# Moving half of three attention tiles' exponentials, and one normalisation, from VectorE to ScalarE in an eight-core decoder layer

## The chip, the cores and the metric

The kernel runs on the eight cores of one Trainium2 chip. Each core works alone on its own sixteen of the 128 sequences, with a copy of all weights; the cores exchange nothing. The metric is the device time of one execution in microseconds, set by the slowest core. A core has five engines with a queue each: TensorE (PE, matmuls), VectorE (DVE), ScalarE (ACT), GpSimd (POOL) and SyncE (SP, which here only issues DMAs). Each engine runs its own instructions in order, and waits on semaphores for the others.

## The reference

Inputs are `x` and a context, both 128 x 64 x 128 (sequences, positions, channels), and a mask over the 64 context positions. One decoder layer is computed:

```
x = layernorm(x + mamba(x))                 # 256 channels, 16 states, causal conv of 4 taps
x = layernorm(x + attention(x, context))    # 16 heads of 8 channels, softmax over 64 positions
x = layernorm(x + tanh(x W1 W2 W3 + b))
```

In the first line `mamba` projects to 512 columns, runs a convolution and SiLU, then a recurrence `state = exp(dt A) state + dt B h` along the 64 positions for each of 256 channels and 16 states, reduces the states with `C`, gates and projects back. In the second line each head's scores have the row maximum subtracted ahead of the exponential, and the sum of the exponentials divides the product with the values.

## The kernel before, in words

A core's sixteen sequences are two groups of eight, so a group has 512 rows (sequence and position), which are four tiles of 128 rows for everything that has rows on the partitions.

**The recurrence** takes 32 steps `s`, 16 for each group: step 0 to 15 are group 0, 16 to 31 are group 1. In a step, ScalarE writes exp(dt A) for two blocks of channels to PSUM (`exp_da`, line 733, two instructions of 128x504), GpSimd forms dt B h for the next step (`dbu_of`, line 1283, 128x1024, three buffers), and VectorE runs two scans (line 1020, 128x512 each). The states are then multiplied by C: on GpSimd for the steps in `POOL_C` (line 1291), on VectorE for the others (line 1028). TensorE sums the products over the states (`add_y`, line 682). The wait of a scan is for both inputs; `dbu_of(s)` waits until scan `s - 3` has read its buffer.

**The rest of group 0** is spread over the steps 16 to 31, while group 1's recurrence runs. Each engine has a list by step (`pieces(s)` on VectorE and ScalarE, `WORK[s]` on TensorE), which is carried out after that step's own instructions. For group 0:
- Step 18 and 19: VectorE takes mean and variance of the output projection (`statistics`), GpSimd raises the variance to -1/2 (`deviation`), VectorE writes `x1`, the normalised rows, in four instructions (`sum_normalised`, line 1057).
- Step 20 and 21: TensorE transposes `x1` (`x1tr`, line 444), ScalarE copies the transpose (`x1T`), TensorE multiplies by the query weights (`qT`, line 601), ScalarE copies that.
- Step 22, 24, 26, 28: the scores of tile 0 to 3 (`sc0` to `sc3`). TensorE writes the mask (line 608) and the products of queries and keys (line 617) to the banks 4 and 5, eight heads in each. VectorE's `less_maxima` takes the maxima of sixteen heads (line 1087, 128x1024) and writes scores less maxima to SBUF (line 1089, 128x1024), which frees the two banks for the next tile. All four tiles use the same two banks.
- Step 23, 25, 27, 29: ScalarE's `exp_probs` takes the exponential of a tile in SBUF (line 799, 128x1024). TensorE then transposes the probabilities (`pt0` and `pt1` for tile 0, line 624) and multiplies by the values (`pv0`); ScalarE copies the transposes at step 24, 26, 28, 30 (`copy_probs`).
- Step 25, 27, 29, and after the steps: VectorE divides by the sums (`divide`).

TensorE's order at an odd step puts the scores of the next tile ahead of the transposes of this one. Before some pieces it runs a few products of zeros (`KEEP_WARM`, line 484, 128x512 bf16), whose results nothing reads. Group 1's attention follows after step 31 with nothing beside it.

SyncE stores nothing in these steps but loads: the spread copies of dt, u, B, C, and the keys of group 1 (`load_keys(1)`), which wait until `sc3` of group 0 is done.

The wait for a bank is `released(engine, tile, group)`: it waits until the reader of that tile has counted up the bank's semaphore.

Of the kernel before, what the change touches and what calls it, by code (L numbers as in the profile page):

```python
# [6 lines left out]
def decoder_layer(nc, t, out_dram):  # L7
# [4 lines left out]
    B, S, D = t["x"].shape  # L12
    P = 128
# [10 lines left out]
    H = 16  # L24
# [32 lines left out]
    def copies(pair):  # L57
# [30 lines left out]
        20: [("x1tr", 0, 5), ("qT", 0, 4)],  # L88
        21: [("ffw", 0, 7)],
# [24 lines left out]
    def tiles_in(part):  # L114
# [1 line left out]

    END = max(WORK) + 1

    KEEP_WARM = {("raw0", 0): ("raw0", 0, 1), ("sc1", 0): ("pt0", 0, 3), ("pv0", 0): ("pv0", 0, 3), ("pv1", 0): ("pv1", 0, 3), ("pv2", 0): ("pv2", 0, 3),
                 ("pv3", 0): ("pv3", 0, 4), ("wob", 1): ("wob", 1, 1), ("x2trb", 1): ("x2trb", 1, 2)}  # L120

    BEGUN = {("pt6", 0): ((1, "outpa"), (1, "outpb")), ("wob", 1): ((1, "ffna"),), ("x2trb", 1): ((1, "ffnb"),)}
# [19 lines left out]
    with ctx:  # L142
# [3 lines left out]
        def sem(name):  # L146
            return ctx.enter_context(nc.semaphore(name))
# [105 lines left out]
            sem("conv_tanh"), sem("tg_ready"), sem("exp_ready"), sem("c_ready"), sem("pr_ready"))  # L253
        acc_ready, tapped, h_ready, c_early = sem("acc_ready"), sem("tapped"), sem("h_ready"), sem("c_early")
        hb_ready, x1_biased, x2_ready, f_ready = sem("hb_ready"), sem("x1_biased"), sem("x2_ready"), sem("f_ready")
        less_half, shift_ready, y_gated = sem("less_half"), sem("shift_ready"), sem("y_gated")
        softplus_step = [sem(f"softplus_half{c}_step") for c in range(NH2)]

# [27 lines left out]
        def probs_t(g, j):  # L286

            return prT[:, j % 3, :] if g < G - 1 else dt_rep[:, j, :]

        def by_half(g, i):  # L290

            return (g, i) == (G - 1, NP - 1)
# [137 lines left out]
        def _(pe):  # L430
# [45 lines left out]
            def work(name, g):  # L476
# [142 lines left out]
                    last.then_inc(work_ready, 1)  # L619
                if kind == "pt":  # L620

                    pe.wait_ge(pr_ready, g * NP + c // 2 + 1 + (by_half(g, c // 2) and c % 2))
                    for i in range(NP):
                        last = nc.tensor.transpose(bank[:, i * P:(i + 1) * P], probs(g, c // 2)[:, c % 2, i * P:(i + 1) * P],  # L624
                                                   ident[:, :])
                    last.then_inc(work_ready, 1)
# [80 lines left out]
        def _(act):  # L707
# [9 lines left out]
            def copy(name, g, dst, func=ACT.Copy, **kw):  # L717
# [2 lines left out]
                    src = src[:, 0:dst.shape[1] * dst.shape[2]].rearrange("p (i d) -> p i d", i=dst.shape[1])  # L720
                read_out(A(dst, src[:, 0:dst.shape[1]] if len(dst.shape) == 2 else src, func, **kw), name, g)  # L721

            def exp_da(s):

                g, n = divmod(s, STEPS)
                half, q, first = step_of(n)
                if n % HALF < 2 or EARLY <= s < 2 * EARLY:
                    if s >= EARLY:
                        act.wait_ge(dt_loaded[half * 2 + n % 2], (g + 1) * 2 * 16)
                for c in range(2):  # L730
                    wait(act, scanned, (s - 1) * 2 + c + 1)
                    src = held(f"dtrep{2 * s + c}", 0) if s < EARLY else dt_rep[:, first + c, :]
                    A(da[:, c, :].rearrange("p (b s) -> p b s", b=NB)[:, :, 1:],  # L733
                      src.rearrange("p (b s) -> p b s", b=NB)[:, :, 1:], ACT.Exp,
                      scale=a_rep[:, first + c, q:q + 1]).then_inc(exp_ready, 1)

            def copy_c(pair):

# [49 lines left out]
            def exp_probs(g, i):  # L788

                if by_half(g, i):  # L790
                    for half in range(2):
                        if half == 0:
                            act.wait_ge(less_half, 1)
                        else:
                            released(act, f"sc{i}", g)
                        A(probs(g, i)[:, half, :], probs(g, i)[:, half, :], ACT.Exp).then_inc(pr_ready, 1)
                    return
                released(act, f"sc{i}", g)
                A(probs(g, i), probs(g, i), ACT.Exp).then_inc(pr_ready, 1)

# [22 lines left out]
            def pieces(s):  # L823

                if s == 0:
                    copy("hrep3", 0, dbu[:, 1, R:2 * R])
                if s == 1:
                    for turn in range(3):
                        softplus(0, 1, turn)
                    nc.scalar.preload_act_table_set("exp_and_others")  # L830
                if s in (4, 5):
                    tanh_conv(1, s - 4)
                if s == 7:
                    nc.scalar.preload_act_table_set("natural_log_exp_and_others")
                if s == 8:
                    copy("ssp", 1, ssp[0:SSP, 1, :])
                if s in (9, 10):
                    softplus(1, 0, s - 9)
                    softplus(1, 1, s - 9)
                if s == 10:  # L840
                    softplus(1, 0, 2)
                if s == 11:
                    softplus(1, 1, 2)
                if s == 19:
                    nc.scalar.preload_act_table_set("exp_and_others")
                if s == 11:
                    act.wait_ge(consts_in, N_CONSTS * 16)
                    A(bq[:, :], bq[:, :], ACT.Copy, scale=QSCALE).then_inc(act_const, 1)
                    copy("wtr", 0, wT[:, :, :])
                    copy("ctr", 0, ctxT[:, :])  # L850
                if s == 13:
                    keys(0)
                if s == 14:
                    values(0)
                    copy("ctr", 1, ctxT[:, :])
                if s == 16:
                    values(1)
                    copy("ftr", 0, fT)
                if s == 18:
                    copy("faux", 0, f_aux)  # L860
                if s == 20:
                    copy("x1tr", 0, x1T[:, :])
                if s == 21:
                    act.wait_ge(act_const, ACT_CONSTS)
                    query(0)
                if s == 23:
                    copy("ffw", 0, w_ffn[:, :])
                    keys(1)
                if s in (23, 25, 27, 29):
                    exp_probs(0, (s - 23) // 2)  # L870
                if s in (24, 26, 28, 30):
                    copy_probs(0, (s - 24) // 2)

# [61 lines left out]
        def _(dve):  # L935
# [140 lines left out]
            def less_maxima(g, i, halves=(slice(0, 2),)):  # L1076

                dve.wait_ge(work_ready, ready(f"sc{i}", g))
                bank = bank_of(f"sc{i}", g)
                if g == 0 and i >= 2:  # L1080

                    dve.wait_ge(work_ready, ready(f"pt{2 * (i - 2) + 1}", g))
                for turn, half in enumerate(halves):
                    src = ps[:, bank:bank + 2, :].rearrange("p c (h s) -> p c h s", s=S)[:, half]
                    dst = probs(g, i).rearrange("p c (h s) -> p c h s", s=S)[:, half]
                    top = nmax[:, i % 2, half.start * HP:half.stop * HP].rearrange("p (c h) -> p c h", h=HP)
                    V.tensor_reduce(top, src, AX.X, ALU.max, negate=True).then_inc(max_ready, 1)  # L1087
                    dve.wait_ge(max_ready, g * NP + i + 1 + turn)
                    last = V.tensor_tensor(dst, src, top.unsqueeze(3).to_broadcast([P, half.stop - half.start, HP, S]), ALU.add)  # L1089
                    if turn < len(halves) - 1:  # L1090
                        last.then_inc(less_half, 1)
                read_out(last, f"sc{i}", g)
# [31 lines left out]
            def pieces(s):  # L1124
                if s == 2:
                    step_sizes(0, 1)
                if s in (5, 6):
                    silu_conv(s - 5)
                if s == 10:
                    gate_y(0, 0)  # L1130
                    step_sizes(1, 0)
                if s == 11:
                    step_sizes(1, 1)
                if s == 20:
                    output_bias()
                if s == 17:
                    gate_y(0, 1)
                if s == 19:
                    sum_normalised(0, 0, "outp", x1[:, 0, :, :])
                if s == 18:  # L1140
                    statistics(0, rows("outp", 0))
                if s in (22, 24, 26, 28):
                    less_maxima(0, (s - 22) // 2)
                if s in (25, 27, 29):
                    divide(0, (s - 25) // 2)
                if s == 25:
                    gate_y(1, 0)
# [245 lines left out]
```

## Time and profile before

| | |
|---|---|
| median of 3 runs | 194.44 us (192.18 to 195.09) |
| the profiled execution | 194.12 us |
| its span, on the slowest core (core 3) | 192.4 us |
| spans of the eight cores | 186.5, 187.1, 191.1, 192.4, 190.1, 189.7, 188.0, 185.3 us |
| their mean granted TensorE clock | 0.892, 0.892, 0.766, 0.774, 0.785, 0.777, 0.893, 0.900 |
| busy: PE, DVE, ACT, POOL | 154.3 (80%), 157.2 (82%), 104.9 (55%), 134.9 (70%) us |
| idle of ACT ahead of its exponentials (line 733) | 23.1 us in all, 22.4 of it for the scan |

The profile shows one execution on its slowest core; the profiled execution's time exceeds its span by 1.7 us, which lie around the first and the last instruction. The busy shares are means over the whole execution, and stages differ: the steps 16 to 31 fill the time from about 88 to 146 us on core 3. In the timeline a row begins with start and duration in microseconds, then the engine (PEld is TensorE's weight load), the line, the operation, what it writes and reads with shapes, how many instructions of that kind follow each other there, and in brackets the engine's idle time ahead of them and what ended it. Instructions that follow each other overlap by about a tenth of a microsecond, so the next start comes a little before the end that the duration gives.

### The profile page before, as it was taken

The page shows a single profiled execution, that of the slowest core. Times are in us where ns is not written, and L with a number is a line of the kernel's source. Part 1 is how long each engine was busy: PE and PEld are TensorE (multiplying, and loading weights), DVE is VectorE, ACT ScalarE, POOL GpSimd, SP SyncE. Part 2 cuts the span into 40 slices and gives each one's busy share as a digit, 9 for nine tenths or more (in the row PEclk, how much of TensorE's full clock was granted, in tenths as well). Part 3 has the DMA queues.
Part 4 walks back from the last instruction along what each step waited for, and adds up shares of the span by engine and source line. Part 5 has one row for each costly group of instructions (what it writes and reads, how often), then busy time and mean ns, then how long its engine had stood idle before and what let it go on. Part 6 is the DMA issues. An engine that isn't in the chain of part 4 may idle for free.

```text
span 192.4 us, 3297 instructions; the slowest of 8 cores (185.3 to 192.4 us)
## 1 busy us (share of the span) xinstructions
PE 154.3 (80%) x844; PEld 67.6 (35%) x844; DVE 157.2 (82%) x256; ACT 104.9 (55%) x169; POOL 134.9 (70%) x81
## 2 busy tenths in 40 slices
PE   6988999998569298667918998999986699998630
PEld 2535343322013114033602234335542542697320
DVE  6196479899899999899699999999987659836572
ACT  3674365755388857875626659376650213852331
POOL 7772044489999999999799999999964246001431
PEclk9996788888867658676765788888888858889965
DMA  4810479989862079821699100000110000000003
GB/s 105 213 28 14 111 135 214 183 252 209 179 148 77 2 151 231 232 73 23 228 192 208 33 2 0 0 3 10 22 24 4 2 0 0 3 3 0 0 2 111
DMA packets 15872, 16.49 MB, mean 86 GB/s; under 512 B 4839, under 2 KB 9646, under 8 KB 15854
## 3 DMA queue, kind: packets, MB, share of 16 engines
q1 hardware_dynamic: 15572, 16.26, 35.3%
q8 instruction: 7, 0.11, 0.3%
q14 instruction: 11, 0.09, 0.2%
q10 hardware_dynamic: 282, 0.02, 0.1%
HBM read 6.71 MB, written 0.66 MB: 38 GB/s over the span
## 4 chain that ended last, share of the span: by engine, by line
PE 23%; POOL 23%; issue 20%; DVE 19%; DMA 6%; SPq 3%; ACT 3%; DVEq 1%; POOLq 1%; ACTq 0%
POOL dbu L1283 14%; POOL st L1291 7%; DVE st L1020 5%; PE ps L624 4%; SPq L320 3%; DMA dt_rep<-dt 3%; DMA u_rep<-u 3%; PE ps L617 3%; DVE stats L1044 2%; DVE prT L972 2%; PE ps L682 2%; PE ps L690 2%; PE ps L635 2%; POOL u L1299 2%; DVE st L1028 2%
## 5 line engine op out<-in xcount | busy, mean ns | idle before, releaser
L1020 DVE TENSOR_TENSOR_SCAN st<-ps,dbu 128x512 f32<-128x512 f32 x64 | 74.8, 1209 | 4.0 <-POOL dbu L1283 1.8
L1283 POOL TENSOR_TENSOR dbu<-u_rep,b_rep 128x1024 f32<-128x1024 f32 x30 | 70.3, 2363 | 5.3 <-DVE st L1020 2.7
L733 ACT ACTIVATE ps<-dt_rep,a_rep 128x504 f32<-128x504 f32 x60 | 40.5, 683 | 23.1 <-DVE st L1020 22.4
L682 PE MATMUL ps<-st,ysel 128*32 128x512 f32 (+1 forms) x130 | 32.5, 775 | 7.2 <-POOL st L1291 6.1
L1291 POOL TENSOR_TENSOR st<-st,c_rep 128x1024 f32<-128x1024 f32 x14 | 33.0, 2360 | 1.7 <-DVE st L1020 1.6
L1324 POOL TENSOR_TENSOR rstd<-var_eps,minus_half 128x2 f32<-128x2 f32 (+1 forms) x9 | 7.3, 807 | 31.3 <-DVE var_eps L1050 31.3
L1028 DVE TENSOR_TENSOR st<-st,ps 128x1024 f32<-128x1024 f32 x17 | 20.3, 1196 | 0.0
L682 PEld LDWEIGHTS ps<-st,ysel 128*32 128x32 f32 x130 | 4.5, 119 | 27.8 <-issue 27.6
L1087 DVE TENSOR_REDUCE nmax<-ps 128x16 f32<-128x1024 f32 (+1 forms) x9 | 9.8, 1093 | 2.1 <-PE ps L617 2.1
L617 PE MATMUL ps<-k_bd,qT 64*64 64x512 f32 x64 | 10.6, 737 | 0.0
L1330 POOL TENSOR_TENSOR dbu<-dbu,b_rep 128x512 f32<-128x512 f32 x2 | 2.5, 1266 | 10.9 <-ACT dbu L721 10.9
L546 PE MATMUL ps<-h,w_x 128*96 128x512 f32 x8 | 5.5, 777 | 4.9 <-DVE h L981 3.9
L742 ACT ACTIVATE ps<-c_rep 128x512 f32<-128x512 f32 x14 | 8.3, 590 | 1.7 <-DVE st L1028 1.7
L529 PE MATMUL ps<-xTp,w_conv 128*128 128x512 f32 x16 | 9.0, 713 | 0.0
L665 PE MATMUL ps<-h,skip 128*128 128x512 f32 x8 | 5.8, 821 | 3.6 <-DVE yg L1036 3.6
L721 ACT ACTIVATE prT<-ps 128x512 f32<-128x512 f32 x8 | 4.6, 597 | 6.7 <-PE ps L624 6.6
L484 PE MATMUL ps<-warm 128*128 128x512 bf16 x20 | 6.6, 434 | 0.9 <-ACT prT L721 0.9
L444 PE MATMUL ps<-ident,x 128*128 128x128 f32 x12 | 2.9, 369 | 5.1 <-DVE x L1057 5.1
L972 DVE SCALAR_TENSOR_TENSOR prT<-ps,vec,prT 128x488 f32<-128x488 f32 (+2 forms) x6 | 4.3, 732 | 2.7 <-ACT prT L751 2.3
L608 PE MATMUL ps<-maskneg,identb 128*128 128x512 bf16 x16 | 5.9, 460 | 0.5 <-DVE u_rep L1089 0.5
L466 PEld LDWEIGHTS ps<-w_out,yg 128*128 128x128 f32 x32 | 5.4, 244 | 2.4 <-issue 2.3
L624 PE MATMUL ps<-ident,pr 128*128 128x128 f32 x32 | 5.2, 311 | 1.1 <-DVE att L1100 1.1
(170 smaller groups left out, 273.2 us busy)
## 6 DMA issues: line engine op xcount, KB each, us to landing
dt_rep<-dt SPq DMA_DIRECT2D x16, 256.0 KB, 4.6
u_rep<-u SPq DMA_DIRECT2D x16, 256.0 KB, 5.1
c_rep<-bc_rows SPq DMA_DIRECT2D x8, 256.0 KB, 4.8
b_rep<-bc_rows SPq DMA_DIRECT2D x7, 256.0 KB, 3.4
x_in<-in_x_dram SPq DMA_DIRECT2D x2, 256.0 KB, 4.6
w_conv<-in_L_attn_conv_w_dram SPq DMA_DIRECT2D x1, 512.0 KB
ctx_in<-in_ctx_dram SPq DMA_DIRECT2D x2, 256.0 KB, 3.4
k_bd<-kT SPq DMA_DIRECT2D x32, 16.0 KB
```

The source lines that it names most:

```text
L529: last = mm(bank, w_conv[:, tap, c * P:(c + 1) * P], xTp[:, g, :, tap:tap + S], start=False, stop=tap == KC - 1)
L617: last = mm(banks[half][b * S:(b + 1) * S, :], qT[heads, (2 * c + b) * S:(2 * c + b + 1) * S], k_bd[heads, 2 * c + b, :, :], start=False, ...
L624: last = nc.tensor.transpose(bank[:, i * P:(i + 1) * P], probs(g, c // 2)[:, c % 2, i * P:(i + 1) * P], ident[:, :])
L682: last = mm(ps[j * C32:(j + 1) * C32, Y_BANK, cols], ysel[:, :], st[:, states(s), c * R + cols.start:c * R + cols.stop], start=False, stop ...
L733: A(da[:, c, :].rearrange("p (b s) -> p b s", b=NB)[:, :, 1:], src.rearrange("p (b s) -> p b s", b=NB)[:, :, 1:], ACT.Exp, scale=a_rep[:, ...
L742: A(ps[:, C_BANK, :], c_rep[:, q, :], ACT.Copy).then_inc(c_ready, 1)
L972: ins = V.scalar_tensor_tensor(acc[:, :, back:], raw[:, :, 0:S - back], vec[:, c, tap:tap + 1], acc[:, :, back:], ALU.mult, ALU.add)
L1020: V.tensor_tensor_scan(st[:, states(s), c * R:(c + 1) * R], da[:, c, :], dbu[:, s % NDB, c * R:(c + 1) * R], 0.0, ALU.mult, ALU.add).then_ ...
L1028: V.tensor_tensor(both, both, ps[:, C_BANK, :].unsqueeze(1).to_broadcast([P, 2, R]), ALU.mult).then_inc(cs_ready, 1)
L1087: V.tensor_reduce(top, src, AX.X, ALU.max, negate=True).then_inc(max_ready, 1)
L1283: Q.tensor_tensor(dbu[:, s % NDB, :].rearrange("p (c r) -> p c r", c=2), u_rep[:, first:first + 2, :], b_rep[:, q, :].unsqueeze(1).to_broa ...
L1291: Q.tensor_tensor(both, both, c_rep[:, q, :].unsqueeze(1).to_broadcast([P, 2, R]), ALU.mult).then_inc(cs_pool, 1)
```

## The change

For the tiles 0, 1 and 2 of group 0 VectorE still takes all sixteen maxima, but writes scores less maxima for the first eight heads only (128x512). The other eight heads' exponentials are taken by ScalarE directly from PSUM, one instruction of 128x64 for each head with minus the maximum as bias: three of them at step 23, 25, 27, ahead of the exponential of the first half (128x512); two between the two `exp_da` of the next step; three after these. The scores' banks are free after the last of them, no longer after VectorE's subtraction. On TensorE the scores of the next tile come after the two transposes, the second of which waits for the last head; the three products of zeros ahead of `sc1` are gone. Tile 3 and group 1 are as before.

`x1` of group 0 is written by ScalarE at step 20 (four instructions with a bias and a scale for each partition); at step 19 VectorE computes the bias (`shift`, 128x4) in place of the four instructions.

```diff
-        23: [("sc1", 0, 4), ("pt0", 0, 6), ("pt1", 0, 7), ("pv0", 0, 6)],
-        25: [("y0", 1, 3), ("sc2", 0, 4), ("pt2", 0, 7), ("pt3", 0, 6), ("pv1", 0, 7)],
-        27: [("sc3", 0, 4), ("pt4", 0, 6), ("pt5", 0, 7), ("pv2", 0, 6)],
+        23: [("pt0", 0, 6), ("pt1", 0, 7), ("sc1", 0, 4), ("pv0", 0, 6)],
+        25: [("y0", 1, 3), ("pt2", 0, 7), ("pt3", 0, 6), ("sc2", 0, 4), ("pv1", 0, 7)],
+        27: [("pt4", 0, 6), ("pt5", 0, 7), ("sc3", 0, 4), ("pv2", 0, 6)],
...
-    KEEP_WARM = {("raw0", 0): ("raw0", 0, 1), ("sc1", 0): ("pt0", 0, 3), ("pv0", 0): ("pv0", 0, 3), ...
+    KEEP_WARM = {("raw0", 0): ("raw0", 0, 1), ("pv0", 0): ("pv0", 0, 3), ...
...
+        def by_head(g, i):
+            return g == 0 and i < NP - 1
...
                 if kind == "pt":
-                    pe.wait_ge(pr_ready, g * NP + c // 2 + 1 + (by_half(g, c // 2) and c % 2))
+                    if by_head(g, c // 2) and c % 2 == 1:
+                        released(pe, f"sc{c // 2}", 0)
+                    else:
+                        pe.wait_ge(pr_ready, g * NP + c // 2 + 1 + (by_half(g, c // 2) and c % 2))
...
+            def exp_heads(i, first, last):
+                for head in range(first, last):
+                    j = head - HP
+                    ins = A(pr[:, i % 2, 1, j * S:(j + 1) * S], ps[:, bank_of(f"sc{i}", 0) + 1, j * S:(j + 1) * S], ACT.Exp,
+                            bias=nmax[:, i % 2, head:head + 1])
+                if last == H:
+                    read_out(ins, f"sc{i}", 0)
...
             def exp_da(s):
...
+                    if c == 0 and s in (24, 26, 28):
+                        exp_heads((s - 24) // 2, HP + 3, HP + 5)
...
             def exp_probs(g, i):
...
+                if by_head(g, i):
+                    act.wait_ge(max_ready, i + 1)
+                    if i >= 2:
+                        act.wait_ge(work_ready, ready(f"pt{2 * (i - 2) + 1}", g))
+                    exp_heads(i, HP, HP + 3)
+                    act.wait_ge(first_less, i + 1)
+                    A(pr[:, i % 2, 0, :], pr[:, i % 2, 0, :], ACT.Exp).then_inc(pr_ready, 1)
+                    return
...
+                if s == 20:
+                    act.wait_ge(x1_shift, 1)
+                    for i in range(NP):
+                        last = A(x1[:, 0, i, :], held("outp", 0)[:, i * D:(i + 1) * D], ACT.Identity, bias=shift[:, i:i + 1],
+                                 scale=rstd[:, 0, i:i + 1])
+                    read_out(last, "outp", 0)
...
+                if s in (24, 26, 28):
+                    exp_heads((s - 24) // 2, HP + 5, H)
...
             def less_maxima(g, i, halves=(slice(0, 2),)):
...
+                    if by_head(g, i):
+                        V.tensor_tensor(dst[:, 0], src[:, 0], top[:, 0].unsqueeze(2).to_broadcast([P, HP, S]), ALU.add
+                                        ).then_inc(first_less, 1)
+                        return
...
                 if s == 19:
-                    sum_normalised(0, 0, "outp", x1[:, 0, :, :])
+                    dve.wait_ge(rstd_ready[0], 1)
+                    V.scalar_tensor_tensor(shift[:, :], mv[:, 0, :, 0], -1.0, rstd[:, 0, :], ALU.mult, ALU.mult).then_inc(x1_shift, 1)
```

## Rows read from the trace of the kernel before

**Rows 1.** The chain that ended last, its shares of the span by line.

```profile
by line: issue 19.7%; POOL dbu L1283 13.8%; POOL st L1291 6.7%; DVE st L1020 5.1%; PE ps L624 3.5%; SPq L320 3.2%; DMA dt_rep<-dt 2.9%; DMA u_rep<-u 2.8%; PE ps L617 2.7%; DVE stats L1044 2.5%; DVE prT L972 2.0%; PE ps L682 1.9%; PE ps L690
```

**Rows 2.** Timeline of GpSimd on core 3, steps 19 to 30.

```profile
96.94 4.66 POOL L1283 TENSOR_TENSOR dbu<-u_rep,b_rep 128x1024 f32<-128x1024 f32 x2
...
115.42 2.35 POOL L1283 TENSOR_TENSOR dbu<-u_rep,b_rep 128x1024 f32<-128x1024 f32 x1
...
138.72 2.35 POOL L1291 TENSOR_TENSOR st<-st,c_rep 128x1024 f32<-128x1024 f32 x1
```

**Rows 3.** Timeline of VectorE on core 3, steps 19 to 28.

```profile
99.16 1.36 DVE L1057 TENSOR_SCALAR x<-ps,mv,rstd 128x128 f32<-128x128 f32 x4
...
103.30 2.34 DVE L1020 TENSOR_TENSOR_SCAN st<-ps,dbu 128x512 f32<-128x512 f32 x2 [0.35 <-ACT ps L733]
...
110.22 1.23 DVE L1089 TENSOR_TENSOR pr<-ps,nmax 128x1024 f32<-128x1024 f32 x1
111.36 4.56 DVE L1020 TENSOR_TENSOR_SCAN st<-ps,dbu 128x512 f32<-128x512 f32 x4
115.83 1.20 DVE L1087 TENSOR_REDUCE nmax<-ps 128x16 f32<-128x1024 f32 x1
...
118.28 2.33 DVE L1020 TENSOR_TENSOR_SCAN st<-ps,dbu 128x512 f32<-128x512 f32 x2
...
125.09 1.20 DVE L1087 TENSOR_REDUCE nmax<-ps 128x16 f32<-128x1024 f32 x1
...
127.53 2.33 DVE L1020 TENSOR_TENSOR_SCAN st<-ps,dbu 128x512 f32<-128x512 f32 x2
...
133.74 1.20 DVE L1087 TENSOR_REDUCE nmax<-ps 128x16 f32<-128x1024 f32 x1
```

**Rows 4.** Groups of VectorE by shape: busy us, mean ns of one; then idle.

```profile
L1089 DVE TENSOR_TENSOR u_rep<-ps,nmax 128x512 f32<-128x512 f32 x2 | 1.4, 692 | 0.2
```

**Rows 5.** Timeline of core 3 at the output of group 0, which the last step normalises.

```profile
186.59 0.15 DVE L1242 SCALAR_TENSOR_TENSOR shift<-mv,rstd 128x4 f32<-128x4 f32 x1
...
186.84 1.65 ACT L931 ACTIVATE ctx_in<-f,shift,rstd 128x128 f32<-128x128 f32 x4 [0.44 <-DVE shift L1242]
```

**Rows 6.** Timeline of TensorE on core 3, steps 20 to 23.

```profile
100.77 1.09 PE L444 MATMUL ps<-ident,x 128*128 128x128 f32 x4 [4.27 <-DVE x L1057]
102.70 2.05 PE L601 MATMUL ps<-x1T,wT 128*128 128x512 f32 x2 [0.84 <-ACT x1T L721]
...
112.95 0.70 PE L608 MATMUL ps<-maskneg,identb 128*128 128x512 bf16 x2
113.58 1.29 PE L617 MATMUL ps<-k_bd,qT 64*64 64x512 f32 x8
114.80 1.27 PE L624 MATMUL ps<-ident,pr 128*128 128x128 f32 x8
```

**Rows 7.** Timeline of ScalarE on core 3, steps 20 to 24.

```profile
101.96 0.60 ACT L721 ACTIVATE x1T<-ps 128x512 f32<-128x512 f32 x1 [3.05 <-PE ps L444]
102.45 1.28 ACT L733 ACTIVATE ps<-dt_rep,a_rep 128x504 f32<-128x504 f32 x2
...
113.78 0.69 ACT L733 ACTIVATE ps<-dt_rep,a_rep 128x504 f32<-128x504 f32 x1 [0.43 <-DVE st L1020]
```

**Rows 8.** Groups of ScalarE by shape: busy us, mean ns of one; then idle.

```profile
L721 ACT ACTIVATE kT<-ps,bk 128x512 f32<-128x512 f32 x2 | 1.4, 678 | 0.1
L721 ACT ACTIVATE w_ffn<-ps 128x128 f32<-128x128 f32 x1 | 0.3, 258 | 0.0
```

**Rows 9.** Timeline of SyncE's queue: the keys of group 1.

```profile
131.41 12.66 SPq L313 DMA_DIRECT2D k_bd<-kT  x16
```

**Rows 10.** Windows of core 3: busy (instructions) by engine, PEclk the granted TensorE clock.

```profile
100.00:104.00 4.00, 2.39 (x6) 1.22 (x6) 3.65 (x6) 2.04 (x4) 4.00 (x3) 0.50 0.91 213
...
113.00:116.00 3.00, 3.00 (x19) 1.29 (x17) 3.00 (x4) 1.39 (x3) 3.00 (x3) 0.81 0.00 0
```

**Rows 11.** Window of core 0, in the same columns.

```profile
116.00:119.00 3.00, 1.67 (x10) 0.44 (x14) 3.00 (x4) 2.08 (x3) 3.00 (x2) 1.00 0.00 0
```

More of the change, by code:

```diff
@@ L117, in decoder_layer @@
     END = max(WORK) + 1
-    KEEP_WARM = {("raw0", 0): ("raw0", 0, 1), ("sc1", 0): ("pt0", 0, 3), ("pv0", 0): ("pv0", 0, 3), ("pv1", 0): ("pv1", 0, 3), ("pv2", 0): ("pv2", 0, 3),
+    KEEP_WARM = {("raw0", 0): ("raw0", 0, 1), ("pv0", 0): ("pv0", 0, 3), ("pv1", 0): ("pv1", 0, 3), ("pv2", 0): ("pv2", 0, 3),
                  ("pv3", 0): ("pv3", 0, 4), ("wob", 1): ("wob", 1, 1), ("x2trb", 1): ("x2trb", 1, 2)}
@@ L255, in decoder_layer @@
         hb_ready, x1_biased, x2_ready, f_ready = sem("hb_ready"), sem("x1_biased"), sem("x2_ready"), sem("f_ready")
+        first_less = sem("first_less")
+        x1_shift = sem("x1_shift")
         less_half, shift_ready, y_gated = sem("less_half"), sem("shift_ready"), sem("y_gated")
```

## The prediction

> **What bounds the kernel now.** I read the chain of waits first, then the timelines of the engines over the steps 19 to 31, where everything that changes lies. In the chain [rows 1] no line has much: the two products on GpSimd have 20.5% together, the scans 5.1%, and 19.7% is issue. So several queues run nearly level, and the stage has to be read queue by queue.
>
> GpSimd [rows 2]: from 96.94 to 138.72 + 2.35 = 141.07 us it runs 19 products of 128x1024 back to back, 44.1 us or 2.32 each, with no wait. It is one bound. VectorE [rows 3]: from the scan at 103.30, ahead of which it idled 0.35 for ScalarE, it has work without a wait until past the last of these rows. It is the other bound, and it sets when the last step is scanned. How close are they? GpSimd's product for step 25 ends at 115.42 + 2.35 = 117.77, and the scan that reads it starts at 118.28: VectorE is 0.5 us behind GpSimd there. A VectorE that is quicker by more than 0.5 by step 25 only waits for GpSimd. ScalarE and TensorE have idle time in this stage, but each runs in order and hands results on, so what counts is not their busy time but when the scores of the next tile are ready.
>
> **The change, part by part.** All times are of core 3.
>
> *x1 on ScalarE.* VectorE's four instructions run from 99.16 to 100.52 [rows 3]; TensorE's transposes start 0.25 later, at 100.77 [rows 6]; ScalarE's copy at 101.96, then the two exponentials for scan 21 at 102.45 [rows 7], which scan 21 waited for [rows 3]. After the change the bias takes 0.15 on VectorE, ScalarE starts 0.10 behind it, and four such instructions with bias and scale take 1.65 [rows 5]: 99.16 + 0.15 + 0.10 + 1.65 = 101.06, which is 0.54 later than now. TensorE follows ScalarE by 0.14 (copy ends at 101.96 + 0.60 = 102.56, query product starts at 102.70 [rows 6, 7]), not by 0.25, so the transposes, the copy, the exponentials and scan 21 are 0.54 - 0.11 = **0.43 later**. What VectorE saves at step 19 (1.36 less 0.15) buys nothing, because scan 21 already waits for ScalarE: scan 20 ends earlier and VectorE idles longer. Bounds: the upper end is 0.54 without the shorter hop; the lower takes the plain copy of 128x128 from PSUM, 0.26 [rows 8], four of which without overlap end at 100.45, so the step is then 0.2 earlier. I take 0.43 because the form with both operands is the same instruction. Queued behind this wait on ScalarE are the copy of the transpose and the exponentials of step 21, already counted.
>
> *Half the subtraction.* 128x1024 takes 1.23 [rows 3], 128x512 takes 0.69 [rows 4]: 0.54 less on VectorE per tile, **1.62 less** for three.
>
> *The new way to the next scores.* This is the costly part. Before, the two banks came free at the end of VectorE's subtraction, and TensorE wrote the next scores at once, beside the scans. Now they come free after the eighth head on ScalarE, which lies behind both exponentials of the following step; and the scores then stand behind a transpose. Count from the start of scan 23 (25, 27 for the next tiles), which directly follows the subtraction:
> - the second exponential of step 24 starts 113.78 - 111.36 = 2.42 after it [rows 3, 7] (it waits for that scan's second half, as it will), and the next instruction 0.69 - 0.10 = 0.59 later, 0.10 being the overlap of such a pair (2 x 0.69 - 1.28 [rows 7]);
> - three heads. No 128x64 with a bias is in the trace. A plain 128x128 takes 0.26, a plain 128x512 0.60 [rows 7, 8], so 0.0009 a column, and 64 columns fewer make 0.20; a bias adds 0.678 - 0.60 = 0.08 [rows 8]; 0.28 with 0.10 of overlap makes 0.28 + 2 x 0.18 = 0.64;
> - 0.14 to TensorE; four transposes, half of 1.27, 0.64; mask and keys from 112.95 to 113.58 + 1.29 = 114.87, 1.92 [rows 6]; 0.14 to VectorE, taken as the other hop.
>
> Sum: 2.42 + 0.59 + 0.64 + 0.14 + 0.64 + 1.92 + 0.14 = 6.49. VectorE comes to the next maxima after its own work in the same stretch: 115.83 - 111.36 = 4.47 for tile 1 (two steps' scans only), 125.09 - 118.28 = 6.81 for tile 2, 133.74 - 127.53 = 6.21 for tile 3 [rows 3]. So VectorE **waits 2.02** for `sc1`, nothing for `sc2` (0.32 to spare), and **0.28** for `sc3`. GpSimd can't give this back or add to it: its product for step 25 is there at 117.77, and scan 25 then starts at 111.36 + 0.43 - 0.54 + 6.49 + 2.45 - 0.54 = 119.65 (2.45 being 118.28 - 115.83).
>
> Bounds of the heads: below, 0.20 without a price for the bias, three in 0.40; above, the 128x128 with bias and scale, 1.65 / 4 = 0.41 each, 1.24. That is -0.24 to +0.60 on each stall, so the stalls together lie between 1.8 (`sc3` 0.04 late) and 3.8 (2.62, 0.28 and 0.88). I stay near the low end, as 64 columns with one operand is nearer the plain copy. The Trainium skill, "ScalarE: Activation LUTs", section "What ACT_TABLE_LOAD costs", gives a fixed 186 ns, 0.833 ns a column, 93 ns for each per-partition operand and 93 ns of overlap; by it an estimate for three heads is 0.81, and the total below would be 0.34 higher.
>
> *The rest costs nothing.* The two heads between the exponentials of step 24 take 2 x 0.18, and with the first exponential's 0.59 stay under the 1.12 by which the scan's halves follow each other (4.56 for four [rows 3]). The exponential of the first half waits for `first_less`, which VectorE gives 0.69 after the maxima, about when three heads are done. The three products of zeros that go, ran where TensorE will now wait. TensorE's wait for the eighth head holds back the scores and `pv0`, which `divide` reads only at step 25, after two scans and a product. On SyncE's queue the keys of group 1 wait for `sc3`: they were issued at 131.41 and took 12.66 [rows 9]; `sc3` now comes some 3 us later, so they end near 148, with group 1's scores at 156. GpSimd's queue has nothing moved.
>
> **Sum:** 0.43 - 1.62 + 2.02 + 0.28 = **+1.1 us**. Nothing after tile 3 gives it back, since VectorE has no wait but for ScalarE's chain, which moves along. The profiled execution took 194.12 (0.3 under the median of 194.44), so I forecast **195.2 us**. What a measurement of this kernel can tell from no change is about 2%, 3.9 us.
>
> **Rivals.**
> 1. *The scores are not late and the saving counts (faster).* If the chain of 6.49 were some 2 us shorter, VectorE would be earlier by 3 x 0.54 less 0.43. GpSimd caps it: 0.5 at step 25, then another 0.54 from tile 2, so 1.0 at best: 193.1 us. For it: ScalarE is idle half of the stage. Against: the eighth head is fixed behind the second exponential, 2.42 into the stretch, and transposes, mask and keys alone take 2.56 more; 4.47 is out of reach for tile 1. The small form of it is that the loss and gain cancel. It decides if `sc1` is there within 4.5 us of scan 23's start.
> 2. *TensorE's clock falls in the new gap (slower).* Without the products of zeros, TensorE waits some 2 us between `pt0` and `pt1`. It had 0.50 of full speed, its lower level of 1.2 GHz, at 100 to 104, after an idle time of 4.27 [rows 6, 10], and 0.81 at 113 to 116. At 0.50 the 2.56 of transposes, mask and keys become 2.56 x 0.81 / 0.50 = 4.15, 1.59 more. In tile 1 alone that is 196.8; in all three tiles the stalls are 3.61, 1.27 and 1.87, the sum +5.6, 199.7 us, and two of them are needed to pass 2%. Against it: core 0 worked 1.67 of 3 us at 116 to 119 and kept the full clock [rows 11], and the products of zeros ahead of `pv0` to `pv2` stay. The Trainium skill, "TensorE: Matmul & The Clock Gate", section "What's actually happening", says the clock is halved when the array has been idle and comes back after sustained work; by that rule this rival would be the outcome if the gap counts as idle.
> 3. *The heads are dear.* At 0.41 each the stalls are 3.8: 194.12 + 0.43 - 1.62 + 3.8 = 196.7 us. ScalarE would be late for the scans too.
>
> **How the numbers follow.** The forecast's mechanism with a total of 0 to +2 us (0.62); rival 1, and cancellation below 0, 0.20; rival 2, 0.10, of which 0.04 pass 2%; rival 3, 0.08. The range: from rival 1's 193.1 less 0.9, as the runs shown lie 1.9 below to 1.0 above the profiled one, to 197.4, which takes in rival 3 and one cold tile and most of the spread above them: 192.2 to 197.4. Faster by over 2% would need 3.9 us where GpSimd leaves 1.0: 0.02. Slower by over 2%: two cold tiles, or dear heads with more behind them: 0.06. Within: 0.92.
>
> **What would show it.** A wait of VectorE ahead of the maxima of tile 1 of about 2 us, ended by the keys' products (line 617 now), none or little at tile 2, a few tenths at tile 3; scan 21 a few tenths later with a longer wait for ScalarE; heads near 0.28; granted clock still about 0.8 at the second transposes on core 3. GpSimd's back-to-back stretch should break near step 29. I am wrong if VectorE's maxima of tile 1 start without a wait, if GpSimd instead of the scores is what VectorE waits for, or if the time after tile 3 shrinks or grows by itself.

## The result and the profile after

The changed kernel takes 1.0158 times the time of the one before (95% interval 1.0085 to 1.023), +3.0 us (1.6 to 4.4); its median of six runs is 195.15 us. Three runs more of the one before, beside it, brought that median to 192.72, so it is the ratio that counts. A second measurement, among the experiments, gave 1.0123 (1.0053 to 1.0192). Ratios here compare only executions in which no die ran slow as a whole. Whether the loss passes 2% stays open, since the interval reaches 2.3%. The forecast was +1.1 us, inside what a measurement can hardly tell from no change; the direction held, and the forecast size was about a third of the measured one. That the forecast time of 195.2 us lies beside the measured median of 195.15 is luck: it was counted from 194.44, and the kernel before came out lower.

The busy times of the page, and the chain of waits by engine:

```profile
PE 151.2 (78%) x841; PEld 67.2 (35%) x841; DVE 154.9 (80%) x253; ACT 110.2 (57%) x197; POOL 134.8 (69%) x81
PE 32%; DVE 24%; issue 13%; SPq 9%; DMA 9%; ACT 6%; POOL 5%; DVEq 1%; POOLq 0%; ACTq 0%
```

VectorE works 2.3 us less than before, ScalarE 5.3 more, and GpSimd, which led the chain with its two products in [rows 1], has 5% of it. In the stage the longest pieces now alternate between TensorE and VectorE. VectorE's timeline on core 5, the slowest, shows why (last bracket: idle time ahead, and what ended it):

```profile
101.05 2.34 DVE L1056 TENSOR_TENSOR_SCAN st<-ps,dbu 128x512 f32<-128x512 f32 x2 [1.84 <-ACT ps L751]
...
107.48 1.23 DVE L1123 TENSOR_REDUCE nmax<-ps 128x16 f32<-128x1024 f32 x1 [0.73 <-PE ps L623]
108.81 0.69 DVE L1126 TENSOR_TENSOR pr<-ps,nmax 128x512 f32<-128x512 f32 x1
109.42 4.78 DVE L1056 TENSOR_TENSOR_SCAN st<-ps,dbu 128x512 f32<-128x512 f32 x4
117.15 1.23 DVE L1123 TENSOR_REDUCE nmax<-ps 128x16 f32<-128x1024 f32 x1 [2.95 <-PE ps L623]
...
127.28 1.23 DVE L1123 TENSOR_REDUCE nmax<-ps 128x16 f32<-128x1024 f32 x1 [1.31 <-PE ps L623]
...
136.14 1.23 DVE L1123 TENSOR_REDUCE nmax<-ps 128x16 f32<-128x1024 f32 x1 [0.63 <-PE ps L623]
```

In [rows 3] the same maxima start without a wait. Now those of tiles 1 to 3 wait for the products of queries and keys (line 623), 4.9 us in all, and scan 21 waits 1.84 us for ScalarE, where it waited 0.35 in [rows 3]. (The 0.73 ahead of tile 0 is not new: six of the eight cores waited 0.35 to 0.77 there before.) TensorE on the same core:

```profile
110.67 0.72 PE L633 MATMUL ps<-ident,pr 128*128 128x128 f32 x4 [0.87 <-ACT pr L824]
113.31 1.09 PE L633 MATMUL ps<-ident,pr 128*128 128x128 f32 x4 [1.92 <-ACT pr L736]
114.19 1.06 PE L614 MATMUL ps<-maskneg,identb 128*128 128x512 bf16 x2
115.17 1.83 PE L623 MATMUL ps<-k_bd,qT 64*64 64x512 f32 x8
...
123.34 1.02 PE L633 MATMUL ps<-ident,pr 128*128 128x128 f32 x4 [2.38 <-DVE att L1140]
...
133.47 0.72 PE L633 MATMUL ps<-ident,pr 128*128 128x128 f32 x4 [1.18 <-DVE att L1140]
134.02 0.70 PE L614 MATMUL ps<-maskneg,identb 128*128 128x512 bf16 x2
134.65 1.29 PE L623 MATMUL ps<-k_bd,qT 64*64 64x512 f32 x8
```

Two things are to be read here. First, in tile 0 the second transpose waits 1.92 us for the eighth head (line 736), and then the transposes, mask and keys take 113.31 to 117.00, 3.7 us, where those of tile 2 take 133.47 to 135.94, 2.5. Second, the later two second transposes were released by VectorE's divide (line 1140), not by a head. The granted clock of core 5 tells of the first (columns as in [rows 10]):

```profile
110.00:113.00 3.00, 0.72 (x4) 0.47 (x4) 2.88 (x4) 2.80 (x9) 3.00 (x3) 0.81 0.00 0
113.00:116.00 3.00, 2.69 (x10) 1.31 (x14) 1.20 (x1) 2.16 (x5) 3.00 (x2) 0.52 0.01 3
```

TensorE worked 0.72 of 3 us in the gap, and had 0.52 of full speed after it. On seven of the eight cores the granted clock fell to 0.50, its lower level of 1.2 GHz, between the first transpose of tile 0 and the maxima of tile 1. Core 3, on which the prediction wanted about 0.8 at the second transposes, is one of them (its second transpose starts at 111.52):

```profile
111.00:112.00 1.00, 0.48 (x3) 0.51 (x4) 0.88 (x2) 0.87 (x3) 1.00 (x2) 0.50 0.00 0
```

ScalarE on core 5:

```profile
96.77 1.50 ACT L877 ACTIVATE x<-ps,shift,rstd 128x128 f32<-128x128 f32 x4 [0.56 <-DVE shift L1180]
...
109.29 0.72 ACT L736 ACTIVATE pr<-ps,nmax 128x64 f32<-128x64 f32 x3
...
111.84 0.69 ACT L751 ACTIVATE ps<-dt_rep,a_rep 128x504 f32<-128x504 f32 x1
112.46 0.70 ACT L736 ACTIVATE pr<-ps,nmax 128x64 f32<-128x64 f32 x3
```

The second exponential starts 111.84 - 109.42 = 2.42 us after scan 23, as it did in [rows 3, 7].

**A finer measure.** The slowest core's time also holds what lies ahead of the stage (its scan 19 starts at 91.4 to 94.5 us on the cores of the profiled run) and the part behind it, which takes about 44 us at the higher and 47 at the lower granted clock. So I compare the stage by core, from the start of scan 19 to the start of the last half scan, and four points in it. Means over the eight cores of the profiled runs:

| us from scan 19 | before | after | growth of this piece | forecast |
|---|---|---|---|---|
| maxima of tile 0 | 13.51 | 13.90 | +0.39 | +0.43 |
| maxima of tile 1 | 20.44 | 23.25 | +2.42 | -0.54 + 2.02 |
| maxima of tile 2 | 29.70 | 32.71 | +0.20 | -0.54 |
| maxima of tile 3 | 38.35 | 41.91 | +0.55 | -0.54 + 0.28 |
| last half scan | 49.61 | 53.20 | +0.03 | 0 |

The stage is 3.6 us longer on the mean, and the spread grew: 49.2 to 50.1 before, 50.0 to 54.9 after.

### The profile page after: what moved, and what is told of

It reads as the page before. It is cut to its first block, busy times and chain, and to the rows that moved or that the text cites. A ratio compares the mean times of both kernels' runs of the same rounds, so it can differ in the third digit from the quotient of the medians.

```text
span 194.6 us, 3323 instructions; the slowest of 8 cores (188.7 to 194.6 us)
## 1 busy us (share of the span) xinstructions
PE 151.2 (78%) x841; PEld 67.2 (35%) x841; DVE 154.9 (80%) x253; ACT 110.2 (57%) x197; POOL 134.8 (69%) x81
## 4 chain that ended last, share of the span: by engine, by line
PE 32%; DVE 24%; issue 13%; SPq 9%; DMA 9%; ACT 6%; POOL 5%; DVEq 1%; POOLq 0%; ACTq 0%
SPq L326 8%; DVE st L1056 8%; DMA u_rep<-u 6%; PE ps L623 5%; PE ps L633 4%; PE ps L644 4%; DVE st L1064 3%; DMA b_rep<-bc_rows 3%; PE ps L691 2%; POOL dbu L1324 2%; PE ps L614 2%; DVE stats L1080 2%; DVE prT L1008 2%; DVE nmax L1123 2%; PE ps L699 2%
## 5 line engine op out<-in xcount | busy, mean ns | idle before, releaser
L691 PE MATMUL ps<-st,ysel 128*32 128x512 f32 (+1 forms) x130 | 29.2, 777 | 7.6 <-POOL st L1332 4.7
L691 PEld LDWEIGHTS ps<-st,ysel 128*32 128x32 f32 x130 | 4.0, 119 | 25.2 <-issue 24.9
L633 PE MATMUL ps<-ident,pr 128*128 128x128 f32 x32 | 6.5, 339 | 7.2 <-DVE att L1140 4.4
L623 PE MATMUL ps<-k_bd,qT 64*64 64x512 f32 x64 | 11.7, 809 | 0.3 <-ACT qT L846 0.3
L535 PE MATMUL ps<-xTp,w_conv 128*128 128x512 f32 x16 | 10.4, 808 | 0.0
L633 PEld LDWEIGHTS ps<-ident,pr 128*128 128x128 f32 x32 | 4.3, 166 | 11.3 <-issue 11.3
L736 ACT ACTIVATE pr<-ps,nmax 128x64 f32<-128x64 f32 x24 | 5.8, 306 | 3.1 <-DVE nmax L1123 3.1
L614 PE MATMUL ps<-maskneg,identb 128*128 128x512 bf16 x16 | 6.7, 510 | 0.4 <-DVE u_rep L1129 0.4
```

The source lines that it names most:

```text
L535: last = mm(bank, w_conv[:, tap, c * P:(c + 1) * P], xTp[:, g, :, tap:tap + S], start=False, stop=tap == KC - 1)
L614: mm(banks[half], identb[:, :], maskneg[:, :].unsqueeze(1).to_broadcast([P, HP, S]), start=True, stop=False, skip_group_check=True)
L623: last = mm(banks[half][b * S:(b + 1) * S, :], qT[heads, (2 * c + b) * S:(2 * c + b + 1) * S], k_bd[heads, 2 * c + b, :, :], start=False, ...
L691: last = mm(ps[j * C32:(j + 1) * C32, Y_BANK, cols], ysel[:, :], st[:, states(s), c * R + cols.start:c * R + cols.stop], start=False, stop ...
```

## The experiments

Theory A: the next scores come late behind the eighth head, and TensorE's clock falls in the gap, so that what it does after the gap takes longer. Rival B: the lateness is ScalarE's order alone, without the clock. Rival C: x1 on ScalarE is what costs.

**x1 alone.** The kernel before with the x1 part of the change:

```diff
         def by_head(g, i):
...
-            return g == 0 and i < NP - 1
+            return False
...
```

TensorE's order and the products of zeros are as before too.

> Only x1 of group 0 goes to ScalarE; the exponentials, VectorE's subtraction and TensorE's order are as before. I measure by the stage from the start of scan 19 to the start of the last scan half: before 49.2 to 50.1 us on the eight cores, after 50.0 to 54.9. Theory A (the scores come late behind the eighth head, and TensorE's clock falls in the gap, so that transposes, mask and keys take longer): scan 21 comes 0.4 to 0.8 us later than before, the stage is 0.4 us longer, no wait of VectorE ahead of the maxima of tiles 1 to 3, total +0.2%. Rival C (x1 on ScalarE is what costs, by what it does to everything behind it): stage 3 us longer, total +1.5%.

Measured: 1.0011 (0.998 to 1.0043); stage 49.8 to 50.6, mean 50.28, +0.67. No wait ahead of the maxima of tiles 1 to 3. VectorE on core 3:

```profile
97.54 0.15 DVE L1180 SCALAR_TENSOR_TENSOR shift<-mv,rstd 128x4 f32<-128x4 f32 x1
...
102.01 2.34 DVE L1056 TENSOR_TENSOR_SCAN st<-ps,dbu 128x512 f32<-128x512 f32 x2 [1.73 <-ACT ps L751]
```

VectorE saved four instructions and waits 1.73 us instead. x1 is a small loss of the expected kind; rival C falls.

**The heads alone.** The change with x1 written by VectorE as before:

```diff
-                    V.scalar_tensor_tensor(shift[:, :], mv[:, 0, :, 0], -1.0, rstd[:, 0, :], ALU.mult, ALU.mult).then_inc(x1_shift, 1)
+                    sum_normalised(0, 0, "outp", x1[:, 0, :, :])
```

> The change without its x1 part: VectorE writes x1 as before, the heads are as after. Theory A: the waits ahead of the maxima of tiles 1 to 3 are those of after (2.2 to 3.1, 0 to 1.3, 0.3 to 2.0 us), stage 50 to 54.5 us, 0.4 less than after on the mean, total +1.2% on before. Rival C: stage within 0.5 us of before, total +0.1%.

Measured: 1.0093 (1.0061 to 1.0126); stage 50.7 to 54.4, mean 52.80, 0.4 less than after. The waits are 1.8 to 3.2, 0 to 1.3 and 0.3 to 1.9 us. With 3.2 us more than before, the loss belongs to the heads; the 0.4 itself is no more than two executions of the change differ by (a second one, below, has the same mean of 52.80).

**Products of zeros in the gaps.**

```diff
-    KEEP_WARM = {("raw0", 0): ("raw0", 0, 1), ("pv0", 0): ...
+    KEEP_WARM = {("raw0", 0): ("raw0", 0, 1), ("pt1", 0): ("pt1", 0, 6), ("pt3", 0): ("pt3", 0, 6), ("pt5", 0): ("pt5", 0, 6), ("pv0", 0): ...
```

> The change, with six products of zeros (128x512 bf16) on TensorE between the first and the second transpose of tiles 0, 1 and 2, where it waits for the eighth head; nothing reads them. Theory A: the granted clock stays at 0.8 to 1.0 there, transposes, mask and keys take 2.2 to 2.6 us again, VectorE waits 1.3 to 2.0 us ahead of tile 1, nothing ahead of tile 2, 0 to 0.3 ahead of tile 3; stage 49.9 to 51.0 us, total +0.4% on before. Rival B (the scores are late by ScalarE's order alone, the clock plays no part): waits and stage as after, total +1.6%.

Measured: 1.0235 (1.0171 to 1.0299), stage mean 54.6: the total went the wrong way. TensorE on core 3:

```profile
112.59 0.72 PE L633 MATMUL ps<-ident,pr 128*128 128x128 f32 x4 [0.27 <-ACT pr L824]
113.14 1.75 PE L490 MATMUL ps<-warm 128*128 128x512 bf16 x6
115.25 0.72 PE L633 MATMUL ps<-ident,pr 128*128 128x128 f32 x4 [0.36 <-ACT pr L736]
115.80 0.70 PE L614 MATMUL ps<-maskneg,identb 128*128 128x512 bf16 x2
116.42 1.29 PE L623 MATMUL ps<-k_bd,qT 64*64 64x512 f32 x8
...
123.93 1.74 PE L490 MATMUL ps<-warm 128*128 128x512 bf16 x6 [1.67 <-DVE att L1140]
125.50 0.70 PE L633 MATMUL ps<-ident,pr 128*128 128x128 f32 x4
```

In tile 0 it did what theory A says: 2.5 us of transposes, mask and keys, and a wait of 1.71 ahead of tile 1 on every one of the eight cores. In tiles 1 and 2 the products need the bank of the second transpose, which holds the product with the values until the divide; they start behind it, not in the gap, and add their 1.7 us to the path (waits 1.5 to 2.8 and 2.07). I had overlooked that bank, here as in the prediction.

**In the gap of tile 0 alone**, where the bank is free:

```diff
-    KEEP_WARM = {("raw0", 0): ("raw0", 0, 1), ("pv0", 0): ...
+    KEEP_WARM = {("raw0", 0): ("raw0", 0, 1), ("pt1", 0): ("pt1", 0, 6), ("pv0", 0): ...
```

> The change, with the six products of zeros in the gap of tile 0 alone, where the second transpose's bank is free (for tiles 1 and 2 that bank holds the product with the values until VectorE's divide, so products put there came behind the divide). Theory A: VectorE waits 1.7 us ahead of tile 1 on all cores, as with products in all three gaps, against 1.3 to 3.1 in the change; ahead of tiles 2 and 3 as in the change (0 to 1.3, 0.3 to 2.0); stage about 52.3 us, total +1.1% on before. If the clock plays no part: wait of tile 1 as in the change, stage 53.2 us.

Measured: the wait of tile 1 is 1.32 on six cores and 1.71 on the two with a lower clock. The stage is 50.0 to 52.5, mean 51.38, so 1.8 us less than after. Of this, 1.2 us is the wait of tile 1 (mean 1.42 against 2.63); the rest lies ahead of tiles 2 and 3, which the edit doesn't touch, and where single cores still wait up to 0.8 and 1.9. VectorE and the clock on core 3, one of the latter two:

```profile
116.17 1.23 DVE L1123 TENSOR_REDUCE nmax<-ps 128x16 f32<-128x1024 f32 x1 [1.71 <-PE ps L623]
...
133.93 1.23 DVE L1123 TENSOR_REDUCE nmax<-ps 128x16 f32<-128x1024 f32 x1 [0.64 <-PE ps L623]
```

```profile
113.00:116.00 3.00, 2.62 (x16) 0.93 (x16) 1.34 (x2) 2.52 (x7) 3.00 (x2) 0.81 0.01 3
```

The clock at the second transposes stays at 0.81, against 0.52 on core 5 after. Work that nobody reads shortens the wait: the clock plays its part, and rival B, by which it plays none, falls for tile 1. ScalarE's order alone still leaves 1.42 of the 2.63 us. The ratio doesn't show the gain: it is 1.0177 (1.0112 to 1.0243), while the medians of all runs, 193.96 against 193.21, lie 0.4% apart. The kernel before spread from 189.47 to 194.62 in that batch, so the stage is the finer measure.

**Only the products of zeros ahead of `sc1` taken away**, from the kernel before:

```diff
-    KEEP_WARM = {("raw0", 0): ("raw0", 0, 1), ("sc1", 0): ("pt0", 0, 3), ("pv0", 0): ...
+    KEEP_WARM = {("raw0", 0): ("raw0", 0, 1), ("pv0", 0): ...
```

> The kernel before without the three products of zeros ahead of sc1, and nothing else. Theory A (the clock falls by the new gap, not by the missing products): TensorE has other work there, stage 49.2 to 50.2 us as before, no wait ahead of the maxima of tiles 1 to 3, ratio 1.00. Rival: the missing products alone let the clock fall; then waits of some tenths to 1 us appear ahead of tiles 1 and 2 and the total grows by 0.3 to 1%.

Measured: stage 49.2 to 49.9, mean 49.55 (before 49.61), no such waits: the missing products alone do nothing to the stage. The ratio was 0.9912 (0.9856 to 0.9968), for which the stage has no cause; so about 1% can appear in a ratio here without one in this stage.

**The next scores ahead of the second transpose:**

```diff
-        23: [("pt0", 0, 6), ("pt1", 0, 7), ("sc1", 0, 4), ("pv0", 0, 6)],
+        23: [("pt0", 0, 6), ("sc1", 0, 4), ("pt1", 0, 7), ("pv0", 0, 6)],     # 25 and 27 alike
```

> The change, with the next tile's scores ahead of the second transpose on TensorE, as both wait for the same eighth head. Theory A: the scores come 0.6 to 1.1 us earlier (the transposes' time, the longer where the clock is at its lower level), so the waits of VectorE fall from 2.9, 0 to 1.3 and 0.6 to 2.0 to about 2.0, 0.3 and 0.3, stage about 51.5 us, total +0.8%. If the transpose isn't what the scores wait behind: waits as after.

Measured: four runs from 195.29 to 195.74, against a median of 193.66 before, 1.0% more; stage 50.8 to 53.2, mean 51.82, waits 1.5 to 2.3, 0 to 0.8, 0 to 0.9. The size is near the expected. ScalarE on core 0 shows why not more:

```profile
115.94 0.60 ACT L730 ACTIVATE prT<-ps 128x512 f32<-128x512 f32 x1 [3.13 <-PE ps L633]
116.44 1.28 ACT L751 ACTIVATE ps<-dt_rep,a_rep 128x504 f32<-128x504 f32 x2
```

The second transpose now comes behind the scores, and ScalarE's copy of it waits 3.13 us with the exponentials of the next step queued behind; scan 25 then waits 0.34 for them.

**The two banks exchanged**, for the divide:

```diff
-        25: [("y0", 1, 3), ("pt2", 0, 7), ("pt3", 0, 6), ("sc2", 0, 4), ("pv1", 0, 7)],
+        25: [("y0", 1, 3), ("pt2", 0, 6), ("pt3", 0, 7), ("sc2", 0, 4), ("pv1", 0, 7)],     # 27: pt4 in 7, pt5 in 6
```

> The change with the banks of the two transposes of tiles 1 and 2 exchanged, so that it is the first of them, no longer the second, whose bank holds the product with the values until VectorE's divide. If the divide holds back the scores of tiles 2 and 3 (as the releaser of the second transpose in the trace of the change says), both transposes now come behind it, and at a granted clock of 0.81 VectorE waits about 0.6 us ahead of tile 2 and 1.2 ahead of tile 3, against 0 and 0.63 in the change where the clock held. If only the eighth head holds them back, the waits are 0 and 0.3 at that clock.

Measured, in one execution: on six cores, whose clock held at 0.81 there, the wait of tile 3 is 1.16 or 1.17, as the divide's bank gives and not the eighth head (1.2 against 0.3 expected). TensorE and VectorE on core 0:

```profile
134.11 1.25 PE L633 MATMUL ps<-ident,pr 128*128 128x128 f32 x8 [1.55 <-DVE att L1140]
```

```profile
127.91 1.23 DVE L1123 TENSOR_REDUCE nmax<-ps 128x16 f32<-128x1024 f32 x1 [2.28 <-PE ps L623]
...
137.30 1.22 DVE L1123 TENSOR_REDUCE nmax<-ps 128x16 f32<-128x1024 f32 x1 [1.16 <-PE ps L623]
```

Ahead of tile 2 the wait was 1.4 to 2.3 and not 0.6: the granted clock fell to 0.50 in that gap on all eight cores, where it had fallen on four in the profiled run of the change.

**All eight heads at once.** x1 is on VectorE, and TensorE's order and its products of zeros are as before (not shown in the diff); ScalarE runs the heads in one go as soon as the maxima are there, and the exponential of the other half only after those of the next step:

```diff
-                    exp_heads(i, HP, HP + 3)
-                    act.wait_ge(first_less, i + 1)
-                    A(pr[:, i % 2, 0, :], pr[:, i % 2, 0, :], ACT.Exp).then_inc(pr_ready, 1)
+                    exp_heads(i, HP, H)
...
-                    if c == 0 and s in (24, 26, 28):
-                        exp_heads((s - 24) // 2, HP + 3, HP + 5)
...
                 if s in (24, 26, 28):
-                    exp_heads((s - 24) // 2, HP + 5, H)
+                    i = (s - 24) // 2
+                    act.wait_ge(first_less, i + 1)
+                    A(pr[:, i % 2, 0, :], pr[:, i % 2, 0, :], ACT.Exp).then_inc(pr_ready, 1)
...
+                    if c > 0 and by_head(g, c - 1):
+                        pe.wait_ge(first_less, c)
```

> x1 on VectorE as before; all eight heads' exponentials run at once at step 23, 25, 27 ahead of the exponentials of the next step, and the exponential of the first half after those; TensorE's order and products of zeros as before (next scores first, which wait for the eighth head and VectorE's half subtraction). Theory A: the eighth head ends about 1.5 us after the start of the scan that follows the maxima instead of 3.7, mask and keys are done about 3.6 us after it, inside VectorE's 4.5 to 6.8, so no wait ahead of the maxima; 0.54 us saved a tile, of which GpSimd's products let about 1.0 in all count: stage 48.4 to 49.2 us, total -0.5%, and VectorE now waits for GpSimd ahead of scan 25. Rival (the heads make ScalarE late for the scans): waits of 0.3 to 0.7 us ahead of scans 24, 26, 28 ended by ScalarE, stage 49.5 to 51 us, total 0 to +0.7%.

Measured: 0.9858 (0.9792 to 0.9925); the median of its six runs is 190.75, against 193.21 for all 23 runs of before in that batch, but only 0.6% under the 191.94 of the six quickest. The stage is 48.4 to 48.7, mean 48.62, 1.0 less than before. On core 2, VectorE and ScalarE:

```profile
114.39 1.20 DVE L1119 TENSOR_REDUCE nmax<-ps 128x16 f32<-128x1024 f32 x1
115.69 0.69 DVE L1122 TENSOR_TENSOR pr<-ps,nmax 128x512 f32<-128x512 f32 x1
116.70 2.34 DVE L1052 TENSOR_TENSOR_SCAN st<-ps,dbu 128x512 f32<-128x512 f32 x2 [0.31 <-POOL dbu L1319]
```

```profile
109.65 1.74 ACT L738 ACTIVATE pr<-ps,nmax 128x64 f32<-128x64 f32 x8
111.22 0.74 ACT L753 ACTIVATE ps<-dt_rep,a_rep 128x504 f32<-128x504 f32 x1
```

Eight heads take 1.74 us, the banks are free 1.6 us after the start of scan 23 (111.39 - 109.77) and not 3.7 (113.16 - 109.42 in the change), the maxima of tile 1 start without a wait, and scan 25 waits 0.31 for GpSimd (0.37 on core 7; the other six reach the maxima of tile 2 at the same 29.0 to 29.1 us from scan 19). That is the cap of rival 1, reached. The granted clock stayed at 0.81 from scan 23 to the maxima of tile 3 on all eight cores. The experiment differs from the change in x1, the order of the heads and TensorE's order together, so how much each gives isn't shown.

**Once more, change and heads at once**, on one chip:

> The change once more, on the same chip as the next one. Theory A: stage 50 to 55 us by core, depending on where TensorE's clock falls; 1 to 2% over before.

> The heads at once, a second time, for its ratio: the stage is 1.0 us shorter, which is 0.5%; a ratio of 0.99 to 1.00 is what the stage explains, 0.986 as in the first run would be more than that.

Measured: the change 1.0123 (1.0053 to 1.0192), stage 50.1 to 54.5, mean 52.80; the heads at once 0.9863 (0.9808 to 0.9919), again 1.4% under before, with a stage of 48.3 to 48.7, mean 48.47. The stage gives 0.5 to 0.6% of these 1.4. Where the rest lies I can't say: ahead of and behind the stage nothing was changed, and the slowest core of a run is picked from eight. It was quicker than both kernels in both measurements.

## Why the prediction was right in direction and short in size

*x1.* Forecast 0.43 later. Scan 21 is 0.57 later on the mean of the cores, the maxima of tile 0 0.39; alone it cost the stage 0.67. The four instructions took 1.50, not 1.65, from PSUM. On cores where scan 21 hadn't waited before, the same path costs a little more. The step held.

*The subtraction.* 0.69 for 1.23, as forecast, in all three tiles.

*The heads.* 0.64 forecast for three, 0.70 to 0.72 measured. An estimate from the Trainium skill, "ScalarE: Activation LUTs", section "What ACT_TABLE_LOAD costs", was 0.81; the measured value lies between. This wasn't what was missing; rival 3 fell.

*The way to the scores.* Forecast 6.49 at the profiled clock of 0.81. With products in the gaps, VectorE on core 3 at that clock:

```profile
111.36 4.78 DVE L1056 TENSOR_TENSOR_SCAN st<-ps,dbu 128x512 f32<-128x512 f32 x4
117.85 1.22 DVE L1123 TENSOR_REDUCE nmax<-ps 128x16 f32<-128x1024 f32 x1 [1.71 <-PE ps L623]
```

From the scan to the maxima it is 117.85 - 111.36 = 6.49. The chain was right to the digit, some of that by errors that cancel (the heads longer, the transposes shorter); the 4.47 beside it grew to 4.78, as the last half scan of step 24 starts 0.2 later and no longer overlaps with the one before. Why isn't shown: ScalarE's exponential for it ends 3.11 us after the start of scan 23 in both kernels. "The rest costs nothing" was off by that much, but only where the wait covers it.

*The failing step is the clock.* I took the 0.81 of before for the 2.56 us of transposes, mask and keys, and gave rival 2, the clock falling in the gap, one chance in ten. It fell to 0.50 on seven of eight cores in both profiled executions of the change: ahead of tile 1 VectorE waited 2.2 to 3.1 us on 7 of 8 cores and 2.1 to 3.1 on 7 of 8 in the second measurement, where 1.32 (full clock) or 1.71 (0.81) is what TensorE gives when the clock holds. With products of zeros in that gap it held at 0.81 or 1.0 on all sixteen cores of two runs. Rival 2's price for one cold tile, +2.7 us, lies nearer to the measured +3.0 than the forecast does. The evidence I had read against it, core 0's full clock at 1.67 us of work in 3 [rows 11], was of a less empty stretch than the new gap, with 0.72 in 3. The Trainium skill, "TensorE: Matmul & The Clock Gate", section "What's actually happening", names idle time as what halves the clock; the trace agrees on seven cores, with 0.52 after the gap on core 5. But on core 2 the clock held through a gap that was even longer, 2.26 us against 1.92:

```profile
113.86 0.63 PE L633 MATMUL ps<-ident,pr 128*128 128x128 f32 x4 [2.26 <-ACT pr L736]
```

```profile
110.00:113.00 3.00, 1.37 (x8) 0.42 (x4) 3.00 (x4) 2.55 (x7) 3.00 (x2) 1.00 0.00 0
```

There the waits are 1.32, none and 0.25 and the stage is 50.0, 0.4 more than the mean of before. With products of zeros in the first gap, core 3 kept 0.81 throughout and its stage was 51.1, 1.5 more than before. So the forecast of 1.1 lies among the cores that keep their clock, and the slowest core is one that doesn't. What decides which core keeps it, no run here shows: core 2 kept 1.0 over 111 to 114 with 0.74 us of work in 3, close to the 0.72 after which core 5 lost it.

*A wait I missed.* The second transposes of tiles 1 and 2 write the bank of the product with the values, free only after VectorE's divide. Before, the scores went ahead of them and it didn't matter; moved behind them, the scores inherit the wait. On core 5 it ends 4.0 us after the start of scan 27 and not 3.7 as the heads (133.22 and 132.96, less 129.22), and at a held clock of 0.81 tile 3 waits 0.63 instead of the 0.28 forecast. The exchange of the banks shows it: 1.16. It is the smaller part of the later waits, though: on the cores whose clock held ahead of tile 3 that wait is 0.25 to 0.64, and on the three where it fell to 0.50 (cores 3, 6 and 7) 1.14 to 1.98. Ahead of tile 2, where the forecast had no wait, the four cores on which the clock fell in that gap wait 1.3, the others not at all.

*Rival 1* described the kernel that wasn't there: its cap of 1.0 us, set by GpSimd, is what the heads at once reached (stage -1.0, with the wait of 0.31 for GpSimd at scan 25). GpSimd's stretch broke in the change as forecast, though earlier:

```profile
124.27 4.69 POOL L1324 TENSOR_TENSOR dbu<-u_rep,b_rep 128x1024 f32<-128x1024 f32 x2
131.75 2.35 POOL L1332 TENSOR_TENSOR st<-st,c_rep 128x1024 f32<-128x1024 f32 x1 [2.80 <-DVE st L1056]
```

It waits 2.80 us for a scan at 131.75; [rows 2] had no wait there.

## What to carry to other kernels

Work that is moved off the busiest engine helps only if it doesn't move the point at which a shared buffer comes free: here 0.54 us saved per tile on VectorE were paid with scores for which VectorE waited 1.3 to 3.1 us in tile 1, and the same exponentials, run before the other instructions of their engine instead of between and after them, with TensorE's old order and without the x1 part, freed the buffer in time and won what the next engine let through. When an instruction is put behind another one on its queue, list every wait of that other one, banks included. And when a wait opens on TensorE, price what follows it at both clock levels, since the slowest core of eight sets the time.

## What the hardware showed that I had not expected

A gap of about 2 us let the granted clock fall to 0.50 on seven cores and left it at 1.0 on one in the same execution, so cores with the same program differ by up to 4.9 us over this stage (50.0 to 54.9), where they had differed by 0.9 before. A high mean clock was no protection: cores 6 and 7, with 0.880 and 0.873 over the whole execution, had the two longest stages of that run, 54.8 and 54.9; in the second execution of the change the two longest, 54.5, were on cores at 0.758.
